# Twelve of sixteen attention batches moved from straight code into a hardware loop of two batches a pass

## The edit

On every engine the iterations 2 to 13 of attention, before written out, become a loop of six passes with two iterations each. In the loop the values that waits compare with, and the row offsets of the loads of x and the stores of the attention's output, come from the loop's register. The iterations -2 to 1 and 14 to 17 stay written out.

```diff
@@ -188,7 +188,12 @@
             if tail:
                 tail(it, k)
 
-    for c in iterations():
+    for c in range(-2, FIRST_LOOP):
+        one(Batch(None, c))
+    with eng.Fori(FIRST_LOOP // 2, (LAST_LOOP + 1) // 2) as i:
+        one(Batch(i, 0))
+        one(Batch(i, 1))
+    for c in range(LAST_LOOP + 1, B + 2):
         one(Batch(None, c))
```

## What the kernel has to compute

```python
scores = jnp.stack([jnp.einsum('bhnd,bhnd->bhn', q, _shift(k, delta, n)) for delta in OFFSETS], axis=-1) * scale
alpha = jax.nn.softmax(scores + pos_bias, axis=-1)          # distances past the start masked
out = sum(alpha[..., i:i+1] * _shift(v, delta, n) for i, delta in enumerate(OFFSETS))
x = _layernorm(x + (flat(out) * sigmoid(x @ Wgate + bgate)) @ Wout + bout)
...
logits = relu(x @ rw1 + rb1) @ rw2 + rb2                    # two best experts of eight
h = relu(einsum('enc,ech->enh', disp, ew1) + eb1[:, None, :])
eo = einsum('enh,ehc->enc', h, ew2) + eb2[:, None, :]
x = _layernorm(x + (eo[ids, pos] * probs).sum over the two)
```

## Baseline

| What | Before |
|---|---|
| median time | 1822.39 us (1819.07 to 1827.93) |
| profiled execution: its own time, span | 1827.93 us, 1826.2 us |
| instructions in the profile | 69624 |
| busy share of the span: PE, DVE, ACT, POOL | 75%, 53%, 49%, 38% |
| mean granted TensorE clock | 0.792 |
| casts of x for a batch: first, last of 16 | 50.7 us, 1175.5 us, so 75.0 us for a batch |
| DMA queue q8 (instructions) | 241 packets, 3.95 MB, 0.9% of 16 engines |

### Its profile

How to read it: one execution, slowest core, us unless ns; L and a number is a source line. 1 busy time by engine, 2 the same in 40 slices (tenths; PEclk the granted TensorE clock), 3 DMA queues, 4 the chain that set the end, 5 groups by cost and what they waited for, 6 DMA issues and landing times. The chain is left out here.

```text
span 1826.2 us, 69624 instructions
## 1 busy us (share of the span) xinstructions
PE 1369.5 (75%) x31232; PEld 872.2 (48%) x31232; DVE 965.3 (53%) x2122; ACT 903.4 (49%) x1552; POOL 696.3 (38%) x652
## 2 busy tenths in 40 slices
PE   0566697877878787787878778687653999999960
PEld 0234454544445454554545455454431566676640
DVE  3215365565547566565566556565462555555425
ACT  2243373544636454464655537364442766555526
POOL 2231243443526344363544436352342123222245
PEclk9766686877869787787877779686576999999985
DMA  9463352534335263443625334252203344444239
GB/s 214 95 179 91 103 115 83 148 90 119 91 96 139 76 151 76 108 95 86 138 80 133 72 103 103 85 125 65 60 16 87 111 96 94 107 110 96 36 35 368
DMA packets 195696, 195.14 MB, mean 107 GB/s; under 512 B 62847, under 2 KB 179663, under 8 KB 192160
## 3 DMA queue, kind: packets, MB, share of 16 engines
q1 hardware_dynamic: 177872, 167.18, 34.8%
q0 software_dynamic: 15360, 15.10, 5.3%
q10 hardware_dynamic: 2176, 8.52, 1.9%
HBM read 115.37 MB, written 86.25 MB: 110 GB/s over the span
## 5 line engine op out<-in xcount | busy, mean ns | idle before, releaser
L404 POOL TENSOR_TENSOR p<-p 128x512 f16<-128x512 f32 x96 | 131.0, 1365 | 285.9 <-ACT p L807 285.8
L827 ACT COPY featT<-gp 128x1024 f16<-128x1024 f16 x96 | 92.7, 1015 | 253.3 <-PE gp L552 253.2
L559 PE MATMUL gp<-featT,wr 128*128 128x512 f16 x768 | 196.1, 414 | 22.1 <-DVE mT L976 16.9
L1124 POOL DMA_INDIRECT disp<-y,sidx x128 | 176.4, 1378 | 52.3 <-issue 37.8
L404 DVE TENSOR_TENSOR p<-p 128x512 f16<-128x512 f32 x96 | 83.6, 871 | 204.9 <-ACT p L807 204.7
L1402 POOL DMA_INDIRECT xln<-y,place x64 | 103.5, 1617 | 220.6 <-DVE y L1544 202.1
L1440 PE MATMUL up<-rowsT,w 128*128 128x512 f16 x768 | 172.3, 385 | 9.2 <-DVE w L1517 5.4
L1454 PE MATMUL dn<-w,h 128*128 128x256 f16 x1536 | 170.1, 273 | 0.0
L806 ACT ACTIVATE p<-st 128x512 f16<-128x512 f32 x192 | 116.3, 606 | 87.6 <-PE st L584 43.3
L1454 PEld LDWEIGHTS dn<-w,h 128*128 128x128 f16 x1536 | 149.7, 98 | 17.3
L1501 ACT ACTIVATE h<-up,b 128x512 f16<-128x512 f32 x128 | 88.2, 689 | 130.1 <-PE up L1440 71.8
(11 more groups left out here) (174 smaller groups left out, 2700.8 us busy)
## 6 DMA issues: line engine op xcount, KB each, us to landing
v_near<-v_dram SPq DMA_DIRECT2D x32, 528.0 KB, 7.8
qk_dram<-qk SPq DMA_DIRECT2D x64, 256.0 KB, 3.4
o_dram<-o_far SPq DMA_DIRECT2D x64, 136.0 KB, 3.3
o_back<-o_dram SPq DMA_DIRECT2D x16, 544.0 KB, 3.9
v_dram<-vs SPq DMA_DIRECT2D x16, 528.0 KB, 3.3
v_far<-v_dram SPq DMA_DIRECT2D x64, 132.0 KB
disp<-y ACTq DMA_DIRECT2D x8, 1040.0 KB, 23.1
rows<-disp SPq DMA_DIRECT2D x16, 520.0 KB, 3.4
```

Of the source, the lines that this page charges most:

```text
L404: engine.tensor_tensor(p16[:, b, 1, :], p32[:, b, :], p16[:, b, 0, :], ALU.subtract).then_inc(is_split, 1)
L559: last = nc.tensor.matmul(dst, lhs(a, c), rhs(b, c), start=(k == 0), stop=(k == len(todo) - 1))
L827: gp_done(nc.scalar.copy(featT[:, i, :, :].rearrange("f c t -> f (c t)"), bank[:, :].bitcast(F16)), n, stage, PART_OF_T[stage], i)
L1124: nc.gpsimd.indirect_dma_start(out=disp[:, :], out_offset=bass.IndirectOffsetOnAxis(ap=sidx[:, t, k:k + 1], axis=0), in_=y16[n.par][:, t, ...
```

## On the chip

Slower: a run takes 2.6% more time than it did.

The changed kernel took 1871.67 us (median of four, 1869.69 to 1876.36) against 1824.97 us: a ratio of 1.026 with a 95% interval of 1.023 to 1.030. The kernel is slower by 47 us.

What follows compares the result with a forecast made beforehand. The prediction took TensorE, the fullest engine in attention, as the bound: 38 us for exposed register waits plus 10 us for five branches back, 48 us on 1822, gave 1870 us, with a range of 1826 to 1920 us.

Steps and rivals of the forecast that it cites:

- The larger term: Attention, TensorE: some 80 register waits a batch, a third exposed at 0.12 us, 3.2 us a batch, 38 us for 12.
- The smaller term: Attention: branches back and the loading of instructions behind them, 2 us for each of five, 10 us.
- The experts' loop: Experts stage, half looped already, used as price: 21.73 us unrolled, 21.82 us looped; an exposed wait costs about 0.12 us.
- the faster outcome: Whole kernel: 1794 us if repeated passes spared 28 us of instruction loading; faster by over 0.5% given 0.08.
- The rival: Attention: passes over the same instructions find some at hand, sparing 28 us, 1794 us; faster by over 0.5% given 0.08.

## Looking back

### Why the prediction met the time, with its two terms the wrong way round

The main cause of the 47 us is TensorE's branch back. Five times it jumps to code that has to be loaded anew (14 more blocks of 16 KB in all), and each such branch took 5.2 to 5.9 us in the trace, where the other engines' took 40 to 67 ns. With TensorE alone looped the kernel kept 40 us of the loss (ratio 1.021, 1.016 to 1.026); with TensorE alone written out straight it kept 9 us (1.004, 1.001 to 1.007). TensorE's 40 us hold its branches and its waits on register values, and the trace divides them: in ten iterations, which lost 41.5 us, the five gaps right behind the branch come to 27.6 us, and the gaps in front of value products that come only with register waits to 8.9 us (0.2 us before). TensorE's busy time is 9.7 us longer at a lower clock, and its other gaps are together 4 us shorter. That the lower clock is a consequence of the gaps is likely from the trace, not shown by a run of its own.

- **The forecast of 1870 us against 1871.67 us.** The direction and the size were right, and the bound too: TensorE is the fullest engine, and what its program loses in attention comes out in the time. That the sum met the time is luck: two errors cancelled.
- **The larger term, 38 us for waits on register values, was far too large.** It took 0.12 us for an exposed wait from VectorE in the experts stage, from one pair of rows, and supposed that a third of some 80 waits on TensorE would be exposed, 3.2 us for a batch. The number of waits was right (83). What the traces show exposed on TensorE is 0.9 us for a batch, at two places where several such waits stand together: 0.6 and 0.3 us. For 12 batches that is an estimate of 11 us. TensorE has some 54 extra instructions for an iteration (41 of arithmetic, 13 semaphore increments); no other gap is new in every iteration. No run separates the register waits from the branch: with the loop made of one pass the kernel took 1824.87 us against 1821.27 us, but in that kernel the register arithmetic had gone from the program as well (14 instructions more than before, against 2,498). On the other four engines the waits and the branches together cost 9 us.
- **The smaller term, 2 us for each of five branches, was mis-sized by a factor of about 3.** It was bounded with a gap of 5.8 us in the trace before and then set to 2. The branch itself took 5.2 to 5.9 us, the gap behind it 5.5 us in the mean, and a second gap of 1.8 us followed 22 products later, at a block start. The iterations with a branch were 11.6 us longer than the mean of before (90.7 against 79.1 us): 58 us for five. The other five were 3.2 us shorter each, 16 us in all, because less was lost at block starts (6.9 against 10.4 us). That leaves 42 us, and the start of the ten iterations came 4 us later and the rest of the kernel was 2 us shorter: the 44 us between the two profiled spans. The lower clock had no term in the sum.
- **The experts' loop was the wrong yardstick, and the trace before showed why.** Its branch back cost TensorE 231 ns, but its body is some 1,280 instructions; the body of attention is some 7,330 (the prediction said 6,000). The prediction used this size only against the faster outcome, and not for the price of the branch. During the second pass of the experts' loop TensorE's instruction queue moved no packet from 1572.4 to 1677.1 us: that code was at hand. The Trainium skill, "Advanced Engine Details and Errata", section "ISA Cache", gives TensorE 128 KB in lines of 16 KB or 256 instructions. By that the experts' body (an estimate from the page: 1,280 / 256 = 5 lines, 80 KB) fits and attention's (29 lines, 458 KB) doesn't. The trace agrees: packets of 16,384 bytes, 14.1 of them for an iteration of about 3,610 instructions, and 231 ns against 5.6 us. The same section has "Only 2 cache lines!", by which the experts' body would not fit either; on TensorE the 231 ns and the queue without a packet decide against that. The same page's "Control Flow Timing" has about 108 ns for a compare-and-branch; where the code was at hand this trace has 40 to 67 ns on the other engines, 83 ns on TensorE not taken and 231 ns taken, and where it wasn't, 5.2 to 5.9 us.
- **The rival, that repeated code would be found at hand and spare 28 us, came true on the wrong engines.** For TensorE the instruction queue moved 14 blocks more than before, not fewer, about three for each branch. For the other four engines it did happen: their queue fell from 47 to 28 packets. It spared no time, as with only these four looped the kernel was 9 us slower.

Open: moving TensorE's branch behind 24 wide products cut the gap in front of the next work from 5.8 to 1.2 us, but the kernel gained nothing clear of the noise (1868.1 us against 1871.7 us, each 47 us over the kernel before that was timed beside it), and 2 us at another alignment. In the first case a stall of 2.7 to 5.0 us at a block start just ahead of the branch took its place; in the second, TensorE ran longer at its lower clock. Which of these is a law of the branch, and which an accident of where the blocks lie, the runs don't tell. A shift of the code by 190 instructions moved the time of the looped kernel by 14 to 17 us, and three passes instead of six saved 5 us at one alignment and 31 at the other (7 and 29 us, each against the kernel before timed beside it), so single runs of this kind can't be read finer than about 10 us.

### What to carry to other kernels

Before a loop replaces straight code, look first at the longest instruction stream's body and only then at the arithmetic of its waits: here TensorE's waits cost about 11 us in 1822 (an estimate from two gaps in each iteration), and the iteration behind a branch over 7,330 TensorE instructions was 6 to 12 us longer than before, while a branch over 1,280 took 0.23 us. In the trace, read the duration of the branch on the loop's own line for each engine, and compare iterations behind a branch with the others. If a long body must loop, give it few passes (three instead of six lost 40 and 32 us at two alignments, not 47 and 61) and keep TensorE's program straight where only the other engines gain from the loop. A loop made of one pass is no test of register waits; count the instructions in its trace before reading its time.

### What the runs showed of the hardware

- Where TensorE works through short matmuls, straight code is itself held up where a new block of 256 instructions begins. In the kernel before, 49 of TensorE's 67 gaps of over 1 us in ten iterations lie there, most of 1 to 2.5 us and one of 5.8 us, and TensorE is idle there for 10.4 us of each 79.1 us. Adding 95 matmuls with their weight loads ahead of the looped code, which moves the block starts by 190 instructions, cost 14 to 17 us.
- TensorE's branch back took 5.2 to 5.9 us in the changed kernel, and 3.3 to 4.7 us in the median with the head or the blocks elsewhere. That the place of the head in its block sets this time is likely, not shown.
- A stalled TensorE also ran slower afterwards. Behind the gap at 575 to 581 us the granted clock was 0.50 from 581 to 588 us, and the 24 query and key products then took 7.7 us, where those of the next iteration took 6.9 us. The same matmuls of ten iterations were busy 628.3 us at a granted clock of 0.77 before and 637.9 us at 0.75 after.
- Code at hand is not loaded again: the four other engines' loops moved no instruction packet between 352 and 1239 us (26 before). With four iterations in the body instead of two the same queue moved more again, 59 packets in all against 28. Nor did the second pass of the experts' loop load anything for TensorE.
